# Attention's product of values and probabilities with a wider moving operand

**Profiler page.** One profiled execution on the slowest core, in us unless ns is written; L12 is line 12 of the kernel. 1 busy time (PEld: TensorE's weight loads), 2 busy tenths in 40 slices (PEclk: granted clock), 3 DMA queues, 4 the chain that ended last, 5 costly groups with the idle time before them and its releaser, 6 DMA issues. The chain is left out here.

```text
span 2293.7 us, 36366 instructions
## 1 busy us (share of the span) xinstructions
PE 2089.5 (91%) x12660; PEld 1854.7 (81%) x12660; DVE 1443.3 (63%) x3005; ACT 786.6 (34%) x1354; POOL 452.5 (20%) x346
## 2 busy tenths in 40 slices
PE   5997999999999935999999999589979999999997
PEld 4886888888888834899888989468768888888886
DVE  6773777777677644556656543477647677776763
ACT  6332333333333312334433322353323333333332
POOL 0001123232332330111101010000102332323232
PEclk9998999999999967778877755599989999999998
DMA  7322445454444324344442230452244444444451
GB/s 246 69 28 52 123 112 120 108 127 104 124 112 116 77 60 111 84 105 112 112 105 82 58 80 11 131 162 31 32 104 105 126 109 119 112 116 119 109 127 20
DMA packets 151894, 227.03 MB, mean 99 GB/s; under 512 B 23728, under 2 KB 99056, under 8 KB 151536
## 3 DMA queue, kind: packets, MB, share of 16 engines
q1 hardware_dynamic: 118768, 182.68, 28.3%
q0 software_dynamic: 33024, 43.01, 11.1%
HBM read 170.06 MB, written 63.44 MB: 102 GB/s over the span
## 5 line engine op out<-in xcount | busy, mean ns | idle before, releaser
L115 PEld LDWEIGHTS f_e_o<-f_w_part,f_e_h_part 128*128 128x128 f32 x3072 | 406.1, 190 | 32.1 <-DVE f_e_h_part L384 11.2
L115 PE MATMUL f_e_o<-f_w_part,f_e_h_part 128*128 128x256 f32 x3072 | 414.6, 285 | 9.9 <-DVE f_e_h_part L384 9.9
L115 PE MATMUL f_e_g<-f_xth,f_w_part 128*128 128x512 f32 x1024 | 372.6, 405 | 21.3 <-PEq L141 21.3
L361 ACT ACTIVATE f_e_gelu<-f_e_g 128x512 f32<-128x512 f32 x256 | 153.9, 601 | 615.3 <-PE f_e_g L115 615.3
L115 PE MATMUL f_e_u<-f_xth,f_w_part 128*128 128x512 f32 x1024 | 360.9, 393 | 0.0
L368 DVE TENSOR_TENSOR f_e_h<-f_e_gelu,f_e_u 128x512 f32<-128x512 f32 x256 | 175.5, 685 | 261.5 <-ACT f_e_gelu L361 170.1
L994 DVE TENSOR_TENSOR f_w_part<-f_w_raw,f_w_part 128x768 fp32r<-128x768 f32 x248 | 236.3, 953 | 73.4 <-ACT f_w_part L953 73.3
L115 PEld LDWEIGHTS f_e_g<-f_xth,f_w_part 128*128 128x128 f32 x1024 | 194.5, 190 | 58.5 <-issue 21.7
L115 PEld LDWEIGHTS f_e_u<-f_xth,f_w_part 128*128 128x128 f32 x1024 | 193.1, 189 | 44.0
L953 ACT ACTIVATE f_w_part<-f_w_raw 128x768 fp32r<-128x768 f32 x248 | 209.4, 844 | 29.4 <-DMA f_w_raw<-in_expert_w 29.3
L115 PE MATMUL f_e_g<-f_xtl,f_w_part 128*128 128x512 f32 x512 | 203.6, 398 | 0.0
(11 more groups left out here) (213 smaller groups left out, 3274.2 us busy)
## 6 DMA issues: line engine op xcount, KB each, us to landing
f_w_raw<-in_expert_w SPq DMA_DIRECT2D x248, 384.0 KB, 3.1
at_q_stack<-q_rows SPq DMA_DIRECT2D x24, 512.0 KB, 8.7
at_k_stack<-k_rows SPq DMA_DIRECT2D x192, 64.0 KB, 5.7
table<-f_p_xn SPq DMA_DIRECT2D x16, 512.0 KB, 5.0
q_rows<-at_q_part SPq DMA_DIRECT2D x32, 256.0 KB, 2.5
k_rows<-at_k_part SPq DMA_DIRECT2D x32, 256.0 KB, 3.1
f_p_x<-in_x SPq DMA_DIRECT2D x8, 512.0 KB, 6.4
x_after_ffn<-f_s_y POOLq DMA_DIRECT2D x8, 512.0 KB, 6.1
```

The lines of the kernel that those rows point to most:

```text
L115: ins = pe.matmul(out, lhs[a], rhs[b], start=first and n == 0, stop=last and n == 2, skip_group_check=True)
L361: self.nc.scalar.activation(self.GEL[u % 2][:], self.GP[u % 2][:], ACT.Gelu).then_inc(self.gelu_done, 1)
```

**Timings so far.**

- median of 3 runs: 2293.31 us (2291.84 to 2297.26)
- profiled execution, its time: 2295.69 us
- profiled execution, its span: 2293.7 us
- mean granted TensorE clock: 0.901
- busy: PE, PEld, DVE, ACT, POOL: 2089.5, 1854.7, 1443.3, 786.6, 452.5 us
- products with the probabilities, line 1782: 168.2 us of matmuls, 169.1 us of weight loads, from 916 to 1452 us

**Computes.**

```python
s_intra = jnp.einsum('bhctd,bhcsd->bhcts', q, k) * scale
a_intra = jax.nn.softmax(s_intra, axis=-1)
intra = jnp.einsum('bhcts,bhcsd->bhctd', a_intra, v)      # the product that is changed
s_inter = jnp.einsum('bhctd,bhjd->bhctj', q, k_means) * scale
s_inter = jnp.where(causal[None, None, :, None, :], s_inter, -jnp.inf)
inter = jnp.einsum('bhctj,bhjd->bhctd', jax.nn.softmax(s_inter, axis=-1), v_means)
out = intra + inter
```

**Modification.** The moving operand of head h becomes the values and ones of heads h to h + 5 (fewer at the end: heads 11 to 15 have 5, 4, 3, 2 and 1), and the output covers as many heads' columns. What it writes to the columns of later heads is not theirs, and those heads' own products, which come later, write over it. Number and order of the matmuls, the stationary operands and the semaphores stay.

```diff
+WIDE = 6
...
                 for q in range(4):
                     h = 4 * i + q
-                    ins = pe.matmul(OB[:, h * (HD + 1):(h + 1) * (HD + 1)], PT[j % 2][i][:, q * P:(q + 1) * P],
-                                    V[s][:, j, h, :], start=True, stop=True)
+                    e = min(h + WIDE, H)
+                    ins = pe.matmul(OB[:, h * (HD + 1):e * (HD + 1)], PT[j % 2][i][:, q * P:(q + 1) * P],
+                                    V[s][:, j, h:e, :].rearrange("p h d -> p (h d)"), start=True, stop=True)
                 ins.then_inc(sem["pv_mm"], 1)
```

**Outcome.** Faster: a run takes 4.7% less time than it did.

The kernel with the change takes 2187.48 us (median of 4 runs, 2182.46 to 2189.03), against 2294.4 us (2291.84 to 2297.26) for the kernel before. The ratio is 0.953, with a 95% interval of 0.951 to 0.955: 107 us less. In the profiled execution the span is 2180.5 us, against 2293.7 us.

A forecast was written before the change was run, and what follows sets the result against it. TensorE at a low clock was taken to bound the attention: 434 us at 0.90, with 25 us of waits and 9 us for columns, gives about 468 us, 68 less, so 2225 us for the kernel, range 2165 to 2288.

The forecast's parts named there:

- The attention is bound by TensorE at a low clock.: Attention, 916 to 1452 us: TensorE matmuls busy 511.0 of 536 us, VectorE next with 284.6 us, granted clock only 0.73.
- Narrow work, and not idling, keeps the clock low.: Attention: the clock stays at 0.50 with TensorE busy 58.0 of 60 us, so narrow work such as 17-column products explains it.
- fall later and come back sooner: Attention: with 102 columns in most products the narrow stretches become denser, so the clock drops later and recovers earlier.
- The price of the columns: some 9 us.: Attention products: 102 columns cost about 0.07 us more for eight records, some 9 us over 128 groups of four heads.
- A clock of 0.90, so 434 us, and 25 us of waits.: Attention: 391 us of full-speed time take 434 us at 0.90; waits for VectorE and ScalarE give back perhaps 25 us.
- The other side, about 2305 us: waits and transposes set the clock.: Attention: the clock falls where it did and columns only cost 9 us, doubled at half clock; chance of slower 0.09.

**Why the prediction was right, and where its sizes were off.**

The main cause of the measured outcome is TensorE's clock. In the attention, which TensorE bounds, the granted clock rose from 0.73 to 0.95 of full speed, and the attention went from 536 to 427 us with the same number of matmul records, 2974. These 109 us are nearly all of the 113 us between the two profiled executions; the medians differ by 107 us. It isn't that the products became cheaper: four heads take 0.81 us at full clock with 102 columns and with 17.

*The attention is bound by TensorE at a low clock.* Right. Its matmuls were busy for 511 of 536 us before, and for 398 of 427 us after.

*Narrow work, and not idling, keeps the clock low.* Right for the staying, and wrong if read for the falling. The clock fell 11 times before and 10 times after, each time at or behind a wait for VectorE (0.56 to 2.63 us before, 1.66 to 2.60 us after). What follows such a wait differs: with 17 columns it stayed low for 10 to 126 us at a stretch, 292 us in all, with 102 for at most 7 us, 41 us in all. The prediction had the clock fall later and come back sooner. The first came true only for waits under 1 us: three of six at full clock brought a fall before, none of ten after, and the three low stretches that this takes away held 37 us. Most of the gain is in the second. With three heads in place of six (51 columns) only the first was had: 7 falls and none behind a short wait, but low stretches of 13 to 127 us, and a ratio of 0.991. That 51 columns always do this isn't shown: with the transposed scores widened besides, one of ten falls stood behind a wait of 0.91 us. The Trainium skill, TensorE: Matmul & The Clock Gate, section What's actually happening, has the clock go by how busy TensorE has been recently. If matmuls in flight were enough to be busy, the trace would differ from it: with matmuls in flight for 121 of the last 126 us the clock stayed at half all the while. The measurement decides, and it shows the return of the clock in or right behind groups of wide matmuls (512 or 256 columns before, products with 102 after) and never behind the products with 17 columns alone. Width alone is not enough either: in those 126 us groups of four float32 records with 256 columns passed and the clock stayed down.

That the clock and not the products as such carries the gain is borne out by the runs that left the products at 17 columns. Streaming the queries of the transposed scores twice, which costs hardly any time (0.50 us in place of 0.47 to 0.48 us for four) and adds nothing to the result, raised the clock to 0.79 and the kernel to a ratio of 0.981. Adding 256 records of useless float32 matmuls, some 40 us of work at full clock, raised it to 0.81 and cost no time on balance (ratio 1.0016, interval 0.9972 to 1.006).

*The price of the columns: some 9 us.* Too high; up to 102 columns the rows show none. The step that failed is to go on in a line from 17 over 68 columns by the lengths of the groups, 1.01 and 1.05 us. These lengths reach past the next start; the distance from start to start, which is what TensorE's time is made of, did not grow. The price begins beyond: with up to twelve heads a group with 204 columns takes 1.24 us, and that kernel, at a clock of 0.96, was slower than the one with six heads (ratio 0.962 against 0.953).

*A clock of 0.90, so 434 us, and 25 us of waits.* Both terms were mis-sized, and in the same direction. The 0.90 was worked out from no row; the way the clock would go was reasoned, its size was a guess. The clock came to 0.95, by which 391 us of full-speed time are 411 us: 23 us of the difference. The 34 us that were put on top for waits and columns came to 16 us (427 less 411). TensorE's idle time in the attention rose by 4 us only, from 25 to 29 us. Together this is the 41 us by which 468 us for the attention was too much: the attention got shorter by 109 us in place of 68, and the kernel by 107 us.

*The other side, about 2305 us: waits and transposes set the clock.* It did not come true. The falls do stand at waits, in both kernels, but it isn't the waits that decide how long the clock is down.

What stays open is why the columns in the products work so much better than elsewhere. Products with 51 columns and the scores streamed twice gave 0.991 and 0.981 alone and 0.977 together, so the gains add at most, where the full width gave 0.953 with fewer additional columns (some 2200 a chunk against 2500, counted from the code). The products stand right behind the waits and the transposes, and their operands are float32 while those of the scores are fp32r; added matmuls with the same number of columns gave a clock of 0.81 in float32, behind the products, and 0.76 in fp32r, ahead of them. Place and number format were not taken apart. Nor was it tried whether the falls go away when the wait for VectorE does.

**What to carry to other kernels.**

Where TensorE is busy and yet slow, look at the granted clock by stretch, and at what stands between a fall and the next rise. If the matmuls there keep the same pace whatever their columns (here 0.81 us for four heads with 17 and with 102 columns), a wider moving operand is free up to a width that has to be measured, and even columns that nobody needs can pay, since they bring the clock back sooner; beyond that width they cost (1.24 us with 204). How much they paid here depended on which matmuls carried them, so measure more than one place. Measure the pace from start to start and not by the records' lengths.

**What was not expected of the hardware.**

The clock stays at 1.2 GHz for 126 us on end with TensorE's matmuls busy for 121 of them. Of six waits of 0.56 to 0.92 us at full clock, three were followed by a fall with products of 17 columns; of ten such waits with 102 columns, none was. The fall does not come at a fixed distance from the wait: with the change it came from 0.3 us before the end of a wait to 1.6 us behind it. Added fp32r matmuls with 238 columns, at 0.11 to 0.16 us a record, raised the clock less (0.76) than float32 ones with the same columns at about 0.16 us (0.81), though they stood at another place. And a mean hides that the falls were 11 before and 10 after while the mean clock went from 0.73 to 0.95.
